# A selective scan over 16 states: B's product on TensorE or GpSimd in place of VectorE, and part of C's product on VectorE

## The diff under test

The sixteen states of a pair are of three kinds, set by a string. For six (P) the product with B is formed by TensorE: v is transposed once for each pair, and a matmul of the transposed v with a diagonal matrix of B, of four 128x128 blocks for each block of channels, writes u to PSUM; ScalarE makes the diagonals once for each chunk. For the ten others (G, R) GpSimd forms it, from v in SBUF into a work buffer. The product with C is formed by GpSimd for P and G, in place in the work buffer, and by VectorE for the four R, from PSUM. Where u lies in PSUM, the decay lies in SBUF, and the other way round. In each step GpSimd's list has the product with C of the step before first, then that with B of the step after next. TensorE's transposes (`zs`) now belong to the state two steps back. v is formed from PSUM, straight from the tanh of dt, once for each block. The buffers change: a ring of five work buffers of 1024 columns, three for B, four for C, and two PSUM slots of 1024 columns. The table spreads the other work over more slots, and some small buffers are shared or reloaded (not shown).

```diff
+NW, NBB, NCB = 5, 3, 4
+
+
+
+KIND = "GRPGPRPGPRPGPGRG"
+BPE = [n for n in range(NST) if KIND[n] in "PQ"]
+BPOOL = [n for n in range(NST) if KIND[n] in "GR"]
+CDVE = [n for n in range(NST) if KIND[n] in "QR"]
...
+        before = steps[i - 1] if 0 < i <= last else None
+        after = steps[i + 1] if i + 1 < last else None
+        summed = steps[i - 2] if 2 <= i < last + 2 else None
+        if before and before[0] + 1 < nch:
+            yield ("cc",) + before
+        if after:
+            if after[2] in BPE:
+                yield ("pb",) + after + (0,)
+            yield ("e",) + after + (0,)
+        if i < last:
+            yield ("s", c, p, n, 0)
+        if before and before[2] in CDVE:
+            yield ("c",) + before + (0,)
+        if i < last:
+            yield from tl.get(slot, ())
+            yield from pair_stages(c, p, n, 0, nch)
+        if i > NST and i < last + 3 and (i - NST) % NST == 2:
+            yield ("yg",) + steps[i - 3][:2] + (1,)
+        if after:
+            if after[2] in BPE:
+                yield ("pb",) + after + (1,)
+            yield ("e",) + after + (1,)
+        if summed:
+            if summed[2] == 0:
+                yield ("dx",) + summed[:2] + (0,)
+                yield ("dx",) + summed[:2] + (1,)
+            yield ("zs",) + summed
+        if i < last:
+            yield ("s", c, p, n, 1)
+        if before and before[2] in CDVE:
+            yield ("c",) + before + (1,)
+        if before and before[2] not in CDVE:
+            yield ("z",) + before
+        if i + 2 < last and steps[i + 2][2] in BPOOL:
+            yield ("gb",) + steps[i + 2]
...
-    s_ring = sb("s_ring", [128, 20 * TC], F32)
+    s_ring = sb("s_ring", [128, (2 * NW + NBB + NCB) * TC], F32)
...
-    s_cli = [sb("s_cli%d" % i, [128, TC], F32) for i in range(2)]
+    s_v = [sb("s_v%d" % i, [128, 2 * TC], F32) for i in range(2)]
+    s_vt = sb("s_vt", [128, 2 * TC], F32)
+    s_db = sb("s_db", [128, len(BPE) * TC], F32)
+    s_bt = sb("s_bt", [128, 32 * NB], F32)
...
-    ps_v, ps_u, ps_y = psum("ps_v", 2 * TC), psum("ps_u", 2 * TC), psum("ps_y", 2 * TC)
+    ps_s, ps_y = psum("ps_s", 4 * TC), psum("ps_y", 2 * TC)
...
-    H = lambda s: pair(s_ring, s % 2)
-    Z = lambda s: pair(s_ring, 2 + s % 2)
-    DA = lambda s, jj: tile(s_ring, 8 + (2 * s + jj) % 4)
-    BB = lambda s: tile(s_ring, 12 + s % 4)
-    CB = lambda s: tile(s_ring, 16 + s % 4)
+    W = lambda s: pair(s_ring, s % NW)
+    WT = lambda s, jj: tile(s_ring, 2 * (s % NW) + jj)
+    SLOT = lambda s, jj: tile(ps_s, 2 * (s % 2) + jj)
+    BB = lambda k: tile(s_ring, 2 * NW + k % NBB)
+    CB = lambda s: tile(s_ring, 2 * NW + NBB + s % NCB)
+    s_dg = [s_dgs[:, 512 * i:512 * (i + 1)] for i in range(2)]
+    s_da3 = [s_wx[0], s_wx[1], s_dgs]
+    ygt = lambda h: s_zg[h][:, :].bitcast(BF16)[:, 0:TC]
+    emptied = lambda s, jj: ("c" if step(s)[2] in CDVE else "s",) + step(s) + (jj,)
...
+                    elif k == "pb":
+
+                        _, c, p, n, jj = st
+                        s = step_no(c, p, n)
+                        pe.wait_ge(*after("ve", c, p, jj))
+                        pe.wait_ge(*after("db", c, BPE.index(n), 1))
+                        if s >= 2:
+                            pe.wait_ge(*after(*emptied(s - 2, jj)))
+                        for tb in range(NB):
+                            last = pe.matmul(SLOT(s, jj)[:, 128 * tb:128 * (tb + 1)], s_vt[:, TC * jj + 128 * tb:TC * jj + 128 * (tb + 1)],
+                                             tile(s_db, BPE.index(n))[:, 128 * tb:128 * (tb + 1)], start=True, stop=True)
+                        last.then_inc(sem[k], 1)
+                    elif k == "vt":
+                        _, c, p, jj = st
+                        ps = bank_for(st)
+                        pe.wait_ge(*after("v", c, p, jj))
+                        for tb in range(NB):
+                            last = pe.matmul(ps[:, 128 * tb:128 * (tb + 1)], s_v[p % 2][:, TC * jj + 128 * tb:TC * jj + 128 * (tb + 1)], s_ident[:, :],
+                                             is_transpose=True, start=True, stop=True)
+                        last.then_inc(sem[k], 1)
...
                     elif k == "zs":
                         _, c, p, n = st
-                        pe.wait_ge(*after("z", c, p, n))
+                        s = step_no(c, p, n)
+                        pe.wait_ge(*after(*cprod(s)))
                         for jj in range(2):
                             for tb in range(NB):
-                                last = pe.matmul(yblock(tb, jj), Z(step_no(c, p, n))[:, jj, 128 * tb:128 * (tb + 1)], s_ident[:, :], is_transpose=True,
+                                last = pe.matmul(yblock(tb, jj), WT(s, jj)[:, 128 * tb:128 * (tb + 1)], s_ident[:, :], is_transpose=True,
                                                  start=False, stop=(n == NST - 1), skip_group_check=True)
                         last.then_inc(sem[k], 1)
...
+                    elif k == "db":
+
+                        _, c, i, q = st
+                        act.wait_ge(*after("be", c))
+                        if c:
+                            act.wait_ge(*after("pb", c - 1, NP - 1, BPE[i], 1))
+                        for tb in (2 * q, 2 * q + 1):
+                            last = act.activation(s_db[:, TC * i + 128 * tb:TC * i + 128 * (tb + 1)], s_ident[:, :], AF.Copy,
+                                                  scale=s_bt[:, 32 * tb + BPE[i]:32 * tb + BPE[i] + 1])
+                        last.then_inc(sem[k], 1)
...
-                        if s >= 2:
-                            act.wait_ge(*after("s", *step(s - 2), jj))
-                        act.activation(DA(s, jj), tile(s_dt[p % 2], jj), AF.Exp, scale=s_Aneg[:, a:a + 1]).then_inc(sem[k], 1)
+                        if n in BPE:
+                            if s >= NW:
+                                act.wait_ge(*after("zs", *step(s - NW)))
+                            to = WT(s, jj)
+                        else:
+                            if s >= 2:
+                                act.wait_ge(*after(*emptied(s - 2, jj)))
+                            to = SLOT(s, jj)
+                        act.activation(to, tile(s_dt[p % 2], jj), AF.Exp, scale=s_Aneg[:, a:a + 1]).then_inc(sem[k], 1)
...
+                    elif k == "gb":
+
+                        _, c, p, n = st
+                        s = step_no(c, p, n)
+                        pool.wait_ge(*after("v", c, p, 1))
+                        pool.wait_ge(*after("bB", c, p, n))
+                        if s >= NW:
+                            pool.wait_ge(*after("zs", *step(s - NW)))
+                        pool.tensor_tensor(W(s), pair(s_v[p % 2], 0), both(BB(bnum(c, p, n))), ALU.mult).then_inc(sem[k], 1)
                     elif k == "z":
                         _, c, p, n = st
                         s = step_no(c, p, n)
                         pool.wait_ge(*after("bC", c, p, n))
                         pool.wait_ge(*after("s", c, p, n, 1))
-                        if s >= 2:
-                            pool.wait_ge(*after("zs", *step(s - 2)))
-                        pool.tensor_tensor(Z(s), H(s), both(CB(s)), ALU.mult).then_inc(sem[k], 1)
+                        if c + 1 < NCH:
+                            pool.wait_ge(*after("cc", c, p, n))
+                        pool.tensor_tensor(W(s), W(s), both(CB(s)), ALU.mult).then_inc(sem[k], 1)
...
                     elif k == "v":
-                        _, c, p = st
-                        v.wait_ge(*after("ds", c, p, 1))
-                        v.wait_ge(*after("xc", c, 2 * p + 1))
-                        i = (NJ * c + 2 * p) % NXC
-                        if c or p:
-                            v.wait_ge(*after("u", *pair_before(c, p), NST - 1))
-                        v.tensor_mul(pair(ps_v, 0), pair(s_dt[p % 2], 0), pair(s_xc, i // 2)).then_inc(sem[k], 1)
-                    elif k == "u":
-                        _, c, p, n = st
-                        s = step_no(c, p, n)
-                        v.wait_ge(*after("bB", c, p, n))
-                        if n == 0:
-                            v.wait_ge(*after("v", c, p))
-                        if s:
-                            v.wait_ge(*after("s", *step(s - 1), 1))
-                        v.tensor_mul(pair(ps_u, 0), pair(ps_v, 0), both(BB(s))).then_inc(sem[k], 1)
+
+                        _, c, p, jj = st
+                        v.wait_ge(*after("ds", c, p, jj))
+                        v.wait_ge(*after("xc", c, 2 * p + jj))
+                        if c or p >= 2:
+                            co, po = (c, p - 2) if p >= 2 else (c - 1, NP + p - 2)
+                            v.wait_ge(*after("gb", co, po, BPOOL[-1]))
+                            v.wait_ge(*after("vt", co, po, jj))
+                        v.scalar_tensor_tensor(tile(s_v[p % 2], jj), BANK[bank["dm", c, p, jj]][:, :], 0.0505 / 0.0495, XC(c, 2 * p + jj),
```

(129 more changed lines are left out.)

203 lines of the change are left out of this document (146 added, 57 removed).

## The program it belongs to

```python
def _L0_attn_b_ref(x, W_in, conv_w, conv_b, W_x, W_dt, b_dt, A_log, D_param, W_out):
    ...                                   # x_conv = silu(conv(x @ W_in)), z_branch
    x_dbl = x_conv @ W_x
    dt_low = x_dbl[..., :DT_RANK]
    Bm = x_dbl[..., DT_RANK:DT_RANK + D_STATE]
    Cm = x_dbl[..., DT_RANK + D_STATE:]
    dt = jax.nn.sigmoid(dt_low @ W_dt + b_dt) * (DT_MAX - DT_MIN) + DT_MIN
    A = -jnp.exp(A_log)
    def step(h, inp):
        dt_t, B_t, C_t, x_t = inp
        dA = jnp.exp(dt_t[:, :, None] * A[None])
        h = dA * h + (dt_t * x_t)[:, :, None] * B_t[:, None, :]
        y_t = jnp.sum(h * C_t[:, None, :], axis=-1)
        return (h, y_t)
    ...                                   # scan over 4096 tokens, 2048 channels, 16 states
    y = (y + x_conv * D_param) * jax.nn.silu(z_branch)
    return y @ W_out
```

## Baseline

| | |
|---|---|
| median of 3 runs | 5060.49 us (5059.02 to 5060.85) |
| profiled execution | 5053.95 us |
| its span, slowest core | 5052.4 us (cores: 5038.8 to 5052.4) |
| VectorE (DVE) busy | 4323.4 us, 86% |
| TensorE (PE) busy | 3108.7 us, 62% |
| ScalarE (ACT) busy | 2586.4 us, 51% |
| GpSimd (POOL) busy | 2559.4 us, 51% |
| mean granted TensorE clock | 0.777 |
| chain that ended last | DVE 40%, issue 25%, PE 22%, POOL 4%, ACT 4% |

### One profiled run, no edit

The page is one execution under the profiler, slowest core; times in us unless marked ns, Lnnn a source line. Parts: engine busy times, 40 slices in busy tenths (PEclk is TensorE's granted clock), DMA queues, the critical chain, the costliest instruction groups (busy, mean ns, idle before and its releaser), DMA issues.

```text
span 5052.4 us, 74037 instructions; the slowest of 8 cores (5038.8 to 5052.4 us)
## 1 busy us (share of the span) xinstructions
PE 3108.7 (62%) x17666; PEld 2205.1 (44%) x17666; DVE 4323.4 (86%) x4213; ACT 2586.4 (51%) x4509; POOL 2559.4 (51%) x1297
## 2 busy tenths in 40 slices
PE   3255666656666566665657567566666656675556
PEld 1034444444444444444445444444444444444443
DVE  5068998889998898988998899988999889899994
ACT  3145653555546564456544665455644655443332
POOL 1235555545555455554555555554555545555552
PEclk8676887778877887777978788678887778786667
DMA  7734554535455354444545455554545545454442
GB/s 229 238 117 147 158 179 144 187 124 175 150 163 172 127 186 153 154 154 145 178 148 173 136 172 156 165 165 132 181 155 159 159 135 182 151 167 157 133 148 96
DMA packets 423060, 801.82 MB, mean 159 GB/s; under 512 B 47408, under 2 KB 85552, under 8 KB 415664
## 3 DMA queue, kind: packets, MB, share of 16 engines
q1 hardware_dynamic: 422640, 797.09, 50.2%
HBM read 745.01 MB, written 51.90 MB: 158 GB/s over the span
## 4 chain that ended last, share of the span: by engine, by line
DVE 40%; issue 25%; PE 22%; POOL 4%; ACT 4%; DMA 3%; DVEq 2%; SPq 0%; ACTq 0%; POOLq 0%
DVE s_ring L1014 18%; DVE ps_u L1002 16%; PE ps_y L683 5%; POOL s_ring L867 4%; PE ps_y L675 3%; DVE ps_v L993 2%; PE ps_b L623 2%; PE ps_a L623 2%; PE ps_a L661 2%; PE ps_b L661 2%; DMA s_ring<-Win 2%; PE ps_b L647 1%; DVE s_ygt L1026 1%; PE ps_a L614 1%; PE ps_b L614 1%
## 5 line engine op out<-in xcount | busy, mean ns | idle before, releaser
L867 POOL TENSOR_TENSOR s_ring<-s_ring 128x1024 f32<-128x1024 f32 x1024 | 2466.9, 2409 | 2199.1 <-DVE s_ring L1014 2066.9
L1014 DVE TENSOR_TENSOR_SCAN s_ring<-s_ring,s_Hcar,ps_u 128x512 f32<-128x512 f32 x1792 | 2216.9, 1269 | 226.8 <-DVE ps_u L1002 181.8
L683 PE MATMUL ps_y<-s_ident,s_ring 128*128 128x128 f32 x8192 | 1425.4, 331 | 1361.5 <-POOL s_ring L867 1361.0
L808 ACT ACTIVATE s_ring<-s_dt,s_Aneg 128x512 f32<-128x512 f32 x2048 | 1446.7, 719 | 936.5 <-DVE s_ring L1014 935.3
L683 PEld LDWEIGHTS ps_y<-s_ident,s_ring 128*128 128x128 f32 x8192 | 1183.8, 173 | 1642.1 <-issue 1617.7
L1002 DVE TENSOR_TENSOR ps_u<-ps_v,s_ring 128x1024 f32<-128x1024 f32 x1024 | 1259.7, 1230 | 83.4 <-DVE ps_v L993 11.6
L675 PE MATMUL ps_y<-s_dd,s_xc 128*128 128x128 f32 x1024 | 233.1, 420 | 260.1 <-DVE s_ygt L1026 256.8
L675 PEld LDWEIGHTS ps_y<-s_dd,s_xc 128*128 128x128 f32 x1024 | 217.2, 322 | 285.3 <-issue 285.3
L1014 DVE TENSOR_TENSOR_SCAN s_ring<-s_ring,ps_u 128x512 f32<-128x512 f32 x256 | 300.2, 1209 | 34.0 <-DVE ps_u L1002 26.5
L723 ACT ACTIVATE s_junk<-s_x 128x1024 bf16<-128x1024 f32 x128 | 134.7, 1053 | 189.9 <-DVE s_x L971 75.0
L813 ACT COPY s_Hcar<-s_ring 128x2 f32<-128x2 f32 x896 | 166.5, 186 | 109.1 <-DVE s_ring L1014 108.0
(11 more groups left out here) (151 smaller groups left out, 3141.4 us busy)
## 6 DMA issues: line engine op xcount, KB each, us to landing
s_ring<-bcr SPq DMA_DIRECT2D x2048, 256.0 KB, 3.6
s_w<-wlin_t SPq DMA_DIRECT2D x48, 1024.0 KB, 6.7
s_winx<-win_t SPq DMA_DIRECT2D x128, 256.0 KB, 4.1
s_winz<-win_t SPq DMA_DIRECT2D x128, 256.0 KB, 3.9
s_x<-x SPq DMA_DIRECT2D x32, 512.0 KB, 5.6
s_ring<-Win SPq DMA_DIRECT2D x8, 2048.0 KB, 16.7
park<-s_x SPq DMA_DIRECT2D x32, 512.0 KB, 4.5
s_dg<-cdiag SPq DMA_DIRECT2D x128, 128.0 KB, 3.9
```

The lines of the kernel that those rows point to most:

```text
L683: last = pe.matmul(yblock(tb, jj), Z(step_no(c, p, n))[:, jj, 128 * tb:128 * (tb + 1)], s_ident[:, :], is_transpose=True, start=False, sto ...
L808: act.activation(DA(s, jj), tile(s_dt[p % 2], jj), AF.Exp, scale=s_Aneg[:, a:a + 1]).then_inc(sem[k], 1)
L867: pool.tensor_tensor(Z(s), H(s), both(CB(s)), ALU.mult).then_inc(sem[k], 1)
L1014: v.tensor_tensor_scan(H(s)[:, jj, :], DA(s, jj), tile(ps_u, jj), s_Hcar[:, a:a + 1] if c else 0.0, ALU.mult, ALU.add).then_inc(sem[k], 1)
```

## A guess before measuring

The prediction took VectorE's limit to pass to three nearly level engines, at 3.85 us a step: 340 us outside the steps, 15 of preparation and 3942 of steps give about 4300 us, between 4090 and 4520.

## On the chip

The edit saved 8.8% of the run time.

The changed kernel took 4624.59 us (median of 4 runs, 4592.21 to 4874.01) against 5060.67 us for the kernel before (median of 4 runs made beside it): the ratio is 0.9117, 95% interval 0.9039 to 0.9195. In some runs, of the kernel before too, the cores of one die (four of the eight) had a lower granted clock and took longer, which moves medians and ratios by up to one per cent, so where this text sets two kernels beside each other it takes the fastest run of each; for the changed kernel that is 4592.2 us, which is also the profiled one, with a mean clock of 0.904 on its cores.

The account below looks back on a forecast made before the run.

Parts of the forecast that it names:

- VectorE no longer forms B's product: Taking B's product off VectorE was to remove 1259.7 us of its work.
- The higher TensorE clock: More matmuls on TensorE should lift its granted clock and buy back part of the added time; no size given.
- VectorE's and GpSimd's loads: VectorE falls from 4323 to about 3400 us; GpSimd's 1408 products at 2409 ns make 3392 us, each 3.3 us a step.
- TensorE's new work: B's product in six states: 3072 float32 matmuls, about 700 us, priced from 1024 like ones that cost 233.1 us.
- the 3.7 us a step for TensorE: TensorE's load per step: 3109 us becomes 3810, at the clock of before.
- the forecast's 3.85: Step time in us with three nearly level engines waiting for each other: 0.75 us less, 770 us over 1024 steps.
- two PSUM slots and five work buffers: The buffers through which the engines wait for each other, so that none reaches its own sum.
- outside the steps: Time beyond the 1024 steps: some 340 us before, with 10 to 20 us more preparation; 15 was used in the sum.

## Afterwards

### Why the prediction was right in its direction and wrong in its size

The forecast was 4300 us (4090 to 4520); the measured time is 4624.59 us, 4592.2 in the fastest run. The kernel became faster, by 8.8% where 15% was forecast.

**The main cause of the gain is that VectorE no longer forms B's product.** Before, VectorE set the step: 2.45 us of scans and 1.23 us for that product, out of 4.57. In the kernel before, with 15/16 of that product left out and nothing moved elsewhere, the time fell from 5059.0 to 4428.7 us, 630 us. The changed kernel gains 467 us of this (5059.0 to 4592.2). The other 163 us are the net of all else that the change does. The higher TensorE clock (0.777 to 0.904) is not needed for the gain: that run had 0.793.

**VectorE's and GpSimd's loads were forecast within 3%.** VectorE was put at about 3400 us and measured 3416.4. GpSimd's products were put at 3392 us and measured 1809.2 + 1510.1 = 3319.3.

**TensorE's new work was counted wrongly.** The forecast set the 3072 new float32 matmuls beside a row of the kernel before with x1024 and 233.1 us, and got 700 us. The profile has two entries for each of these matmuls: the loop behind that row makes 8 for each of 64 pairs, 512, and the 3072 new ones appear as x6144. By that row they would have cost 233.1 x 6 = 1399 us at the clock of before (0.777). They measured 849.3 us at 0.904, and all its other work fell from 3108.7 to 2634.9 us at that clock (the transposes from 1425.4 to 1176.1), which the sum had left at 3109. The count made the sum too small and the clock made it too large: TensorE came to 3484 us where 3810 was forecast. So the 3.7 us a step for TensorE, on which the forecast's 3.85 stood, was itself 0.3 us too high (3484.2 / 1024 = 3.40).

**The step that failed was the pace: 3.85 us a step from three nearly level engines.** The measured pace is 4.10 us, which is 258 us more over 1024 steps. (Another 35 us lie outside the steps: 390 us measured, 355 forecast, since before the change they were already 370 and not 340.) The forecast's step was 0.13 us above its TensorE sum, to allow for two PSUM slots and five work buffers; measured, the step is 0.7 us above what TensorE is busy in one (3.40 us), and the forecast did not name the carry copy at all. No single load is the pace: the three engines are busy 73 to 76% of the span, and with 605 us more for GpSimd the kernel became faster, not slower. What the runs show in its place are handoffs between lists that each engine works through in order:

- The product with C on GpSimd overwrites the scan's result, so it waits until ScalarE has copied the last column to the carry. That copy takes 0.19 us, but it stands in ScalarE's list behind whatever ScalarE waits for, 5.23 us in one place. With the copy reading constants and no product with C waiting for it, the fastest run was 4452.7 us, 139 us less than the changed kernel. This is the largest single cause of the shortfall that was found.
- The four products with C on VectorE did harm. They hold one of the two PSUM slots longer, ScalarE idles 944.8 us for such slots, and the carry copy behind comes late. With all sixteen on GpSimd, 26 products a pair in place of 22, GpSimd's wait for the copy fell from 836.5 to 207.6 us and the kernel took 4541.9 us, 50 less. Together with the free copy it took 4438.2 us, only 15 less than the free copy alone. So much of this may be the same cost, or GpSimd's load, then 89% of the span, hid the rest.
- TensorE's product with B stands between v and the scans of six states: with three quarters of it left out the kernel took 4467.1 us, 125 less. How much of that is TensorE's lighter load and how much its sooner answer was not separated. With the carry copy freed as well it took 4361.2 us, 231 less. So the two are mostly separate; the forecast lies 292 us below the fastest run of the changed kernel.
- The order of GpSimd's list, product with C ahead of that with B, made no difference that could be seen (with the two swapped 4601.6 us in the fastest run, against 4592.2): GpSimd's idle time moved from one product to the other, 919.7 us in all against 893.3.
- VectorE's largest wait, 209.5 us over the steps, is for the tanh and dt ahead of v. With v formed from a constant the time was 4618.4 us, and the scans waited longer for GpSimd and for decays. That edit made v itself 73 us dearer, so the wait's own worth is not known exactly; even if each of the 73 us counted in full, it would be 73 - 26 = 47 us.

Part of the loss was there before the change. When the kernel before was relieved of 1001 us of VectorE's work it gave back only 630, and its scans then waited 248.3 us for the carry copy where they had waited 36.6. Its 4428.7 us, with nothing added to any other engine, already lie above the forecast 4300. What makes up the rest of those 371 us was not taken apart, nor what keeps the first seven chunks at 4.19 us a step where the last, with less other work and no carry, has 3.52. The last chunk differs in both at once.

### What to carry to other kernels

When work is moved until several engines are level, sum the loads for a bound, and then look for small operations of a third engine between two of the large ones: waiting for a 0.19 us copy in a shared list cost 139 us here. Before counting on the relief of the busiest engine, leave its work out and time that alone; it gave 630 of 1001 us. The idle time named after a releaser is not what its removal is worth (836 us of waiting, 139 us of time), and it can simply move to the next operation, as it did when GpSimd's two products were swapped. A row's count must be set against the loop that made it before its price is used.

### What the runs showed of the hardware

Small VectorE operations between two tiles in SBUF can wait for GpSimd. Operations of 128x4 elements in the changed kernel (ns min/median/max):

```profile
L1163 DVE SCALAR_TENSOR_TENSOR s_stB<-s_stB x8: 162/2208/2219, 83.4 to 3757.2; 128x4 f32<-128x4 f32 x8
L1172 DVE SCALAR_TENSOR_TENSOR s_stB<-s_stB x8: 164/2102/2115, 84.7 to 3763.6; 128x4 f32<-128x4 f32 x8
```

In these two groups the median of 2.1 to 2.2 us is near the length of one GpSimd product, and the shortest is 0.16 us; in other groups of such operations the median lies anywhere from 0.13 to 2.2 us. Before, v was a product of two SBUF tiles of 1024 columns, 1205 ns at the shortest, 1209 at the median and 3378 at the longest; now, with one operand in PSUM, each of its two halves takes 661 to 693 ns, and with a constant in SBUF put in for that operand it took 658 to 3885 ns. The Trainium skill (SBUF — State Buffer, "Who interferes with whom") says that a VectorE instruction with two SBUF inputs contends with a GpSimd instruction that reads SBUF, and one with at most one does not. The trace agrees: the scans and products with one operand in PSUM stay within a few per cent (scans 1254 to 1286 ns) beside a GpSimd that is busy 73% of the time.

TensorE's granted clock rose with its work, from 0.777 to 0.904 over the span; with a quarter of the new matmuls it was 0.85 in the fastest run. The two levels are 1.2 and 2.4 GHz, and the old transposes became 17% cheaper (1425.4 to 1176.1 us).
